# Row maxima computed beside the scores, one head's half at a time

**Profiler page.** The page is one execution under the profiler, slowest core; times in us unless marked ns, Lnnn a source line. Parts: engine busy times, 40 slices in busy tenths (PEclk is TensorE's granted clock), DMA queues, the critical chain, the costliest instruction groups (busy, mean ns, idle before and its releaser), DMA issues.

```text
span 561.9 us, 13118 instructions
## 1 busy us (share of the span) xinstructions
PE 482.3 (86%) x4823; PEld 282.7 (50%) x4823; DVE 420.0 (75%) x861; ACT 343.4 (61%) x648; POOL 269.2 (48%) x471
## 2 busy tenths in 40 slices
PE   1989997668787897998698897989999999898897
PEld 1446663223333443343244443447999999644454
DVE  4888748998979978879999866774756656786552
ACT  4556664035757575567456865666666666775873
POOL 3796752425736547546456988850200000066760
PEclk9999999555979997899899998999999999999999
DMA  8899997734424336226225557964644432456651
GB/s 262 281 230 259 311 297 268 240 95 141 117 65 138 93 111 176 86 74 176 86 60 162 177 182 256 318 168 103 149 132 108 111 95 68 131 167 221 198 171 38
DMA packets 97958, 91.62 MB, mean 163 GB/s; under 512 B 30855, under 2 KB 88967, under 8 KB 97887
## 3 DMA queue, kind: packets, MB, share of 16 engines
q1 hardware_dynamic: 88856, 72.56, 43.3%
q0 software_dynamic: 5152, 14.53, 8.7%
q10 hardware_dynamic: 3888, 3.70, 2.1%
HBM read 43.92 MB, written 40.50 MB: 150 GB/s over the span
## 4 chain that ended last, share of the span: by engine, by line
PE 60%; DVE 21%; ACT 8%; issue 4%; DMA 3%; POOL 3%; SPq 0%; DVEq 0%; ACTq 0%; POOLq 0%
PE ps L1485 11%; PE ps L1596 9%; DVE mx L1066 9%; PE ps L1351 9%; PE ps L1465 7%; PE ps L1586 6%; ACT pr_all L963 6%; PE ps L1513 4%; PE ps L1587 3%; DVE mx L1061 3%; PE ps L1388 2%; PE ps L1495 2%; PE ps L1382 2%; PE ps L1460 1%; ACT ysb L899 1%
## 5 line engine op out<-in xcount | busy, mean ns | idle before, releaser
L963 ACT ACTIVATE pr_all<-ps 128x512 f32<-128x512 f32 x320 | 177.5, 597 | 93.7 <-PE ps L1465 91.5
L1066 DVE TENSOR_REDUCE mx<-ps 128x2 f32<-128x768 f32 (+1 forms) x192 | 157.3, 863 | 16.4 <-PE ps L1388 14.7
L1465 PE MATMUL ps<-qs,ks 64*128 64x512 f16 (+3 forms) x512 | 109.2, 319 | 20.2 <-ACT pr_all L963 17.2
L775 POOL TENSOR_SCALAR_AFFINE_SELECT pr_all<-pr_all 128x256 f32<-128x256 f32 (+1 forms) x168 | 70.7, 449 | 91.1 <-ACT pr_all L963 90.5
L1485 PE MATMUL ps<-pr_all,vt 128*17 128x512 f32 (+1 forms) x992 | 82.6, 452 | 0.2 <-DVE yqp L1115 0.2
L1388 PE MATMUL ps<-ks,qs 64*128 64x384 f16 (+3 forms) x512 | 80.9, 334 | 0.0
L1382 PE MATMUL ps<-step,pick 64*128 64x128 bf16 (+1 forms) x640 | 59.1, 223 | 24.0 <-DVE mx L1066 19.3
L1465 PEld LDWEIGHTS ps<-qs,ks 64*128 64x128 f16 x512 | 35.7, 98 | 58.8 <-ACT pr_all L963 41.4
L814 POOL DMA_INDIRECT w_low<-sorted_results,pos x16 | 15.3, 959 | 98.5 <-ACT pr_all L963 96.1
L1382 PEld LDWEIGHTS ps<-step,pick 64*128 64x128 bf16 x640 | 30.3, 98 | 61.1 <-DVE mx L1066 35.1
L1596 PE MATMUL ps<-vt,pr_all 128*128 x312 | 57.5, 273 | 0.9 <-DVE pr_all L1266 0.7
(11 more groups left out here) (222 smaller groups left out, 914.5 us busy)
## 6 DMA issues: line engine op xcount, KB each, us to landing
qs<-q_parts SPq DMA_DIRECT2D x64, 100.0 KB
ks<-k_parts SPq DMA_DIRECT2D x64, 96.0 KB
sorted_rows<-ecmp POOLq DMA_DIRECT2D x10, 512.0 KB, 5.7
sorted_results<-pr_all SPq DMA_DIRECT2D x39, 128.0 KB, 1.9
k_parts<-pr_all SPq DMA_DIRECT2D x16, 256.0 KB, 2.7
q_parts<-pr_all SPq DMA_DIRECT2D x16, 256.0 KB, 2.6
w_h<-in_L_ffn_W_dram SPq DMA_DIRECT2D x16, 256.0 KB, 3.9
w_l<-in_L_ffn_W_dram SPq DMA_DIRECT2D x16, 256.0 KB, 3.2
```

Source lines behind the costliest of these rows:

```text
L775: pool.affine_select(out=v, in_=v, compare_op=ALU.is_ge, fill=0.0, base=0, pattern=[[0, blocks], [1, P]], channel_multiplier=-1).then_inc( ...
L963: act.activation(dst, src, ACT.Exp, scale=SCORE).then_inc(exp_made, 1)
L1066: last = dve.tensor_reduce(mx[:, n1 % 2, :, 2 * g + c, t], ps[:, 2 * (u % 2):2 * (u % 2) + 2, c0:c0 + w], AX, ALU.max)
L1465: last = pe.matmul(dst[:, c0:c0 + w], ks[rows, p, 2 * g + i, t * P:(t + 1) * P], qs[rows, p, 2 * g + i, t * P:S], start=not masked, stop=T ...
```

**Starting point.**

| what | value |
|---|---|
| time, median of 3 runs | 563.33 us (561.94 to 563.72) |
| the profiled execution: its own time, and its span in the trace | 563.7 us, 561.9 us |
| PE busy | 482.3 us (86%) |
| DVE busy | 420.0 us (75%) |
| ACT busy | 343.4 us (61%) |
| scores, line 1465 | 109.2 us busy, 512 products |
| unit's products, line 1388 | 80.9 us busy, 512 products |
| unit's masks, line 1382 | 59.1 us busy, 640 products |
| maxima, lines 1066 and 1061 | 157.3 and 39.1 us busy |
| share of the chain that ended last | PE 60%, DVE 21%, ACT 8% |

**Task.**

```python
xn = _layernorm(x)
# attention on xn, per batch; k, q, v have 16 heads of width 16
attn = jnp.einsum('bqhd,bkhd->bhqk', q, k) * (1.0 / jnp.sqrt(jnp.float32(D)))
bias = slopes[:, None, None] * jnp.tril(rel)        # rel = j - i
bias = jnp.where(j > i, NEG_INF, bias)
attn = jax.nn.softmax(attn + bias[None], axis=-1)
y = jnp.einsum('bhqk,bkhd->bqhd', attn, v).reshape(b, s, e)
...
x = x + (y @ W_proj + b_proj) + _L0_ffn_ref(xn, Wg, W1, W2)
```

**Modification.** Within the loop, the unit that stood ahead of an odd slot is now issued inside the even slot before it and inside that odd slot. The even slot (scores in half 0) carries the unit's masks and products of half 1, the odd slot (scores in half 1) those of half 0, score product and unit product in turn. The wait for the unit's banks now stands ahead of the even slot's scores, after the wait for the exponentials, and the unit is handed to VectorE at the end of the odd slot. The units before the loop, and those at the very first slot, still go through `max_unit`.

```diff
--- before.py
+++ after.py
@@ -1390,6 +1390,28 @@
                     c0 += w
                 last.then_inc(sm_made, 1)
 
+            def unit_wait(u):
+                n1, g, k = u // (NU * NG), u // NU % NG, u % NU
+                if k == 0:
+                    pe.wait_ge(grp_in[n1 % 2][g], 64 * (n1 // 2 + 1))
+                after(pe, max_made, u - 1)
+
+            def unit_mask(u, e, h):
+                ends = [P * (t + 1) for _, t in UNITS[u % NU]]
+                total, step = sum(ends), ends[-1]
+                dst = bank[2 * (u % 2) + e][:, total - step * len(ends):total].rearrange("p (a n) -> p a n", n=step)
+                c0 = step - P + HALF * h
+                pe.matmul(dst[:, :, c0:c0 + HALF], pick64[own_half(e), h, :],
+                          step64[own_half(e), None, :].broadcast_to([HALF, len(ends), HALF]),
+                          start=(h == 0), stop=False, skip_group_check=True)
+
+            def unit_block(u, e, j):
+                n1, g = u // (NU * NG), u // NU % NG
+                i, t = UNITS[u % NU][j]
+                c0, w = sum(P * (t_ + 1) for _, t_ in UNITS[u % NU][:j]), P * (t + 1)
+                return pe.matmul(bank[2 * (u % 2) + e][:, c0:c0 + w], qs[own_half(e), n1 % 2, 2 * g + i, P * t:P * (t + 1)],
+                                 ks[own_half(e), n1 % 2, 2 * g + i, 0:w], start=False, stop=True, skip_group_check=True)
+
             def early_unit(u):
                 if u == 0:
                     pe.wait_ge(rows_in[0], 16 * 8)
@@ -1437,7 +1459,7 @@
             last.then_inc(bias_made, 1)
             pe.wait_ge(y_zero, 1)
 
-            def scores(n, g, k):
+            def scores(n, g, k, unit=None):
                 v = NSJ * (NG * n + g) + k
                 p, (e, cs, ts) = n % 2, PARTS[k]
                 rows = own_half(e)
@@ -1449,23 +1471,37 @@
                     after(pe, exp_made, v - 1)
                 elif v >= V_LAST + len(LAST_BANKS):
                     pe.wait_ge(exp_made, v - len(LAST_BANKS) + 1)
+                if unit is not None:
+                    unit_wait(unit)
                 dst, c0 = score_bank(v), 0
                 masked = n >= MASKED
-                if masked:
-                    apart_ = {0: 1, 1: 6, 2: 4}[ts[0]]
-                    blocks = dst.rearrange("p (a n) -> p a n", n=HALF)
-                    n_b = len(ts) * len(cs)
-                    for h in range(2):
+                apart_ = {0: 1, 1: 6, 2: 4}[ts[0]]
+                blocks = dst.rearrange("p (a n) -> p a n", n=HALF)
+                n_b = len(ts) * len(cs)
+                for h in range(2):
+                    if masked:
                         diag = blocks[:, h:h + apart_ * (n_b - 1) + 1:apart_, :]
                         pe.matmul(diag, late64[rows, h, :], id64[rows, None, :].broadcast_to([HALF, n_b, HALF]),
                                   start=(h == 0), stop=False, skip_group_check=True)
-                for i in cs:
-                    for t in ts:
-                        w = S - t * P
-                        last = pe.matmul(dst[:, c0:c0 + w], ks[rows, p, 2 * g + i, t * P:(t + 1) * P], qs[rows, p, 2 * g + i, t * P:S],
-                                         start=not masked, stop=True, skip_group_check=True)
-                        c0 += w
-                last.then_inc(s_made, 1)
+                    if unit is not None and h == 0:
+                        unit_mask(unit, 1 - e, h)
+                for j, (i, t) in enumerate((i, t) for i in cs for t in ts):
+                    w = S - t * P
+                    last = pe.matmul(dst[:, c0:c0 + w], ks[rows, p, 2 * g + i, t * P:(t + 1) * P], qs[rows, p, 2 * g + i, t * P:S],
+                                     start=not masked, stop=True, skip_group_check=True)
+                    c0 += w
+                    if j == len(ts) * len(cs) - 1:
+                        last.then_inc(s_made, 1)
+                    if unit is not None:
+                        if j == 0:
+                            unit_mask(unit, 1 - e, 1)
+                        if j < len(UNITS[unit % NU]):
+                            made = unit_block(unit, 1 - e, j)
+                if unit is not None:
+                    for j in range(len(ts) * len(cs), len(UNITS[unit % NU])):
+                        made = unit_block(unit, 1 - e, j)
+                    if e == 1:
+                        made.then_inc(sm_made, 1)
 
             def with_v(G, blocks):
                 n, g = G // NG, G % NG
@@ -1633,15 +1669,17 @@
                     G = NG * n + g
                     for k in range(NSJ):
                         u = NSJ * g + k
-                        for m in UNITS_AT(n, u):
-                            max_unit(1 + m // (NU * NG), m // NU % NG, m % NU)
+                        if n + u == 0:
+                            for m in UNITS_AT(0, 0):
+                                max_unit(1 + m // (NU * NG), m // NU % NG, m % NU)
+                        units = UNITS_AT(n, u - u % 2 + 1)
                         if n > 0 and u == 0:
                             pe.wait_ge(c_made, n + 1)
                             after(pe, xadd_made, TB * (n - 1))
                         if (n, g, k) == (SPLIT - 1, 1, 0):
                             pe.wait_ge(pos_made, 2)
                             code = [experts_of(j) for j in range(-(-WORK // SLOTS))]
-                        scores(n, g, k)
+                        scores(n, g, k, NU * NG + units[0] if len(units) else None)
                         if n < B - 1 and u == TURN:
                             after(pe, xadd_made, TB * n - 2)
                             after(pe, tot_read, len([a for a in TOTAL_AT if a < (n, g, k)]))
```

**Predicted.** The prediction took the loop over slots to be bound by a tight ring of PE, DVE and ACT. Its terms summed as 563.3 - 5 + 9 = 567 us, with a range of 553 to 580 us.

**Effect.** Slower: a run takes 1.2% more time than it did.

The changed kernel takes 569.33 us (median of 10 runs, 565.63 to 572.20) against 562.78 us before (10 runs): a ratio of 1.0121, 95% interval 1.0084 to 1.0158, so 6.8 us slower by that ratio.

What follows compares the result with a forecast made beforehand.

Steps and rivals of the forecast that it cites:

- PE, DVE and ACT work in a tight ring: In the loop over slots making maxima: PE busy 22.22 and DVE 20.80 of 25 us, from 230 to 255 us.
- The narrower slack of the banks: In VectorE's maxima for units: banks held longer, about 0.9 us of slack goes per pair of slots, 9 us lost.
- the two waits that the prediction named: Around a unit: its banks taken from the even slot's start, and its handover only at the odd slot's end.
- The forecast wait: PE waiting for VectorE's maxima between 120 and 340 us: 12.1 us before, to grow by 9 us.
- thirteen waits: PE's waits for maxima, 12.1 us in all; 0.9 us more on each makes 12 us, of which 9 kept.
- The unit also no longer fills the time in which odd scores wait for an exponential.: On PE at odd slots: a further loss, named without a size and left out of the sum.
- The products side by side: In three of ten slot pairs other work parts slot and unit; 0.1 to 0.15 us a pair, 4 us gained.
- 1 us more for the odd scores: Odd scores no longer stand behind a whole unit, which may give ACT about 1 us.
- the halves overlap already where nothing parts the slots: In the array: slots and unit already stream together there, both slots with their unit ending 0.79 us after they began.
- 5 us of gain and 9 of loss: Over the whole kernel: 5 us taken off and 9 us added for the banks' lost slack, giving 567 us.

**Why the prediction had the direction right, and what it left out.**

The main cause: placing a unit of maxima inside two slots gives it three waits that it did not have. TensorE waits for the unit's banks one slot earlier, half of the unit stands behind the odd slot's wait for an exponential, and the unit is handed to VectorE only at the end of the odd slot. Put into the kernel before together, with the old order of the products, and with the whole unit behind the exponential, these waits cost 3.56% (582.0 against 562.8 us, 20 us). The changed kernel, with the products side by side, loses 1.21% (569.3 us). The cost goes through VectorE, the tightest engine of the loop (busy for 187.5 of the 217.3 us of batches 0 to 4 in the kernel before): with its reductions shortened, the kernel with the change took 547.3 us and without it 548.6 us, so no loss is left. VectorE also waited longer for the products of units with each wait alone: 24.1, 20.1 and 21.2 us, in the order above, and 29.5 us with all three, against 18.6 us before (120 to 346 us). Point by point:

- **"PE, DVE and ACT work in a tight ring."** This held. In the changed kernel PE is busy for 472.0 us instead of 482.3, and the kernel is 6.8 us slower. The Trainium skill, "TensorEngine Tiling (Array Packing)", section "PSUM Bottleneck", says that array tiling speeds up TensorE but not the reading of its results, which can then become the limit. The traces agree: VectorE's reductions are as long as before (864 ns a piece on line 1066, against 863), and PE's idle time in batches 0 to 4 rose from 35.4 to 49.6 us.

- **The narrower slack of the banks, put at 9 us.** The size was right: the two waits that the prediction named measured 8.6 us together, the wait for the banks ahead of the even slot's scores 6.0 us by itself, the handover at the end of the odd slot 2.5 us. The forecast wait shows too: PE's waits for maxima, from 120 us to the experts, went from 13.2 to 23.7 us in the changed kernel, and to 22.2 us where the early wait alone was moved. The working behind the size did not hold. It made each of thirteen waits 0.9 us longer; with the early wait alone there were 22 waits instead of 15, and their mean went only from 0.9 to 1.0 us. That both ways come to about 9 us is luck.

- **"The unit also no longer fills the time in which odd scores wait for an exponential."** The prediction said so, gave it no price and left it out of its sum. This is the step of the loss that failed. With only the unit put behind that wait (the tie, below), and the old order of the products, the kernel took 575.2 against 562.8 us, 12.2 us more, the largest of the three prices. Before, TensorE made the unit while ScalarE worked; now both the unit and the odd scores start after it. Only a part of this price is explained. In the profiled executions (13.6 us apart) 4.8 us lie in batches 0 to 4, where VectorE's idle time goes from 29.8 to 34.7 us; 6.6 us lie in batch 5 with the experts, and 2.2 us in batch 6, and in these two batches TensorE does not wait for a maximum in either kernel. Another part can be the clock: its mean in the profiled execution was 0.929 against 0.939 before. Executions at like clocks (a median of 575.2 us at 0.932 to 0.934, and of 566.1 us at 0.933 and 0.934 in the kernel before) are still 9 us apart. How the price divides, and whether the waits lowered the clock, was not measured. With all three waits the clock was 0.926, in the changed kernel 0.940.

- **The products side by side, put at 4 us, with 1 us more for the odd scores.** Too small for what this order gives in the changed kernel. With the three waits the old order took 3.56% and the new one 1.21% more than the kernel before: 2.3%, about 13 us, or 1.5 to 3.2% by the ends of the intervals. That the halves overlap already where nothing parts the slots was read rightly: such a pair took 0.79 us before and 0.73 us after. But the estimate was made for the old waits, in which the unit ran while odd scores had to wait. Once the unit waits with them, a unit in front delays the scores (in one such place of the traces by 0.29 us), and side by side it does not. Not all of the 13 us is the standing side by side: half 1 of the unit has also left the odd slot, and so its wait. With the whole unit in the odd slot beside the scores the kernel lost 7.0 us, where the late handover and the tie cost 14.7 us by sum in the old order; by that estimate the place beside the scores alone gives some 8 us. Against the old waits most of the gain only pays back the 12 us of the tie. (The loop has 135 such pairs, 540 masks by four, and not 125.)

So 5 us of gain and 9 of loss (net 4) were about 13 and 20 (net 7) by these runs. The net came near by luck: a price that was left out and a gain that was put too small nearly cancel. They belong together, as the order pays back what the tie costs.

What did not help: with the bank wait put back behind the even slot's scores, the time stayed at 569.5 us, and with the whole unit in the odd slot beside its scores at 570.2 us. Both keep the late handover and the tie to the exponential, of half the unit in the first and of the whole in the second. In both PE is busy for longer (484.2 and 480.9 us against 472.0), which can be overlap that is lost or the lower granted clock (0.930 and 0.934 against 0.940). How their loss divides was not measured.

Open is also where the changed kernel's loss falls. Of the 6.6 us between the spans of the two profiled executions 2.6 us lie in batches 0 to 4. Another 3.0 us lie in the last ten slots of batch 6, which took 14.0 instead of 11.0 us at a granted clock of 0.76 instead of 1.00, partly at the lower of its two levels (1.2 GHz); in the slots of that batch before, TensorE had been busy for 20.3 of 23.9 us at full clock, against 21.4 of 24.1 us in the kernel before. No unit is issued in those ten slots, so the waits do not explain it directly. In batches 0 to 4 the clock was the other way, 0.92 in the changed kernel against 0.90, and over the whole execution it is the same (0.940 and 0.939). So a low clock that fell in another place may have moved part of the loss; whether other executions show the same was not measured.

**What to carry to other kernels.**

When work is woven into a loop of another kind to fill an engine, list the waits that it now inherits and price every one; here, with the old order of the work, an inherited wait was dearer (12.2 us) than the one that looked critical (6.0 us). To separate them, move one wait at a time in the old kernel and leave the order of the work alone: the three prices (1.07, 0.45 and 2.17%) added up to what they cost together (3.56%). In a ring, busy time that is saved on one engine says little (10.3 us less on PE, and 6.8 us slower); look at the idle time of the engine that has the least of it, here VectorE.

**What the runs showed of the hardware.**

Products in the two halves of the array did not keep the order of the program between halves. In the kernel before, both products of the even slot (384 and 128 columns) are issued ahead of the unit's masks, but the masks start in between. The second of the two:

```profile
303.33 0.22 PE L1465 MATMUL ps<-qs,ks 64*128 64x128 f16 x1
```

Two masks started at 303.17 and 303.23, 0.16 and 0.10 us ahead of the 128-column product that stands before them in the program; it started at 303.33, 0.17 us behind the 384-column product in the same half. The Trainium skill, "TensorE: Matmul & The Clock Gate", section "Part 3: Packing small matmuls — row/col tiling", states that matmuls start and end in program order. This trace differs in the starts, and the measurement decides. So the halves overlapped in this pair without the change.
